# ViT tower on one core: embedding and second feed-forward layer exchange places in the tensor engine's order, with PSUM banks given out anew

## The diff under test

In rounds 2 to 5 the two tiles of the embedding move to the start of the round, ahead of the output projection, and the second feed-forward layer takes their two places in the middle of the round. Both embedded tiles now lie side by side in one bank and are read by one addition; both tiles of the output projection likewise. The scores of the two steps take banks 0 and 1 or 1 and 2 of a triple by the step's parity, and the value projection always uses bank `d0`. The first feed-forward layer's parts take `d3`, `d1`, `d0`. The transposes of the context of step `s1` go from behind the three first-layer products to behind the first one, and ScalarE copies their result (`c_out(s1)`) after the first GELU, not after the third. In rounds 6 and 7 the second feed-forward layer comes behind the output projection.

```diff
--- before.py
+++ after.py
@@ -138,13 +138,7 @@
         fold_ps = [s_ps, a_ps, v_ps[0], v_ps[1]]
 
         def qkv_bank(p, f):
-            if f == 2:
-                return v_ps[0] if v_early(p) else d_ps[0 if p else 1]
-            return d_ps[2 + f]
-
-        def v_early(p):
-
-            return 3 <= p < G - 1
+            return d_ps[0 if p else 1] if f == 2 else d_ps[2 + f]
 
         def qk_bank(p, blk):
 
@@ -155,8 +149,7 @@
 
         def score_banks(s):
 
-            first = 1 if s == 1 or (s % STEPS == 0 and s >= 2 * STEPS) else 0
-            return mid[:, first:first + 2]
+            return mid[:, s % STEPS:s % STEPS + 2]
 
         def attn_bank(s):
 
@@ -166,13 +159,15 @@
             return v_ps[1] if p >= 2 else d_ps[0]
 
         def embed_bank(a, t):
+            if a > 3:
+                return v_ps[0][:, t * E:(t + 1) * E]
             return v_ps[t] if a == 2 or (a, t) == (3, 0) else d_ps[t + (2 if a == 1 else 0)]
 
         def turned(bank, n):
             return bank[:].rearrange("p (c t) -> p c t", c=2)[:, :, 0:n]
 
         def ffn_bank(g, f):
-            return d_ps[(3, 2 if g == G - 2 else 0, 1)[f]]
+            return d_ps[((3, 2, 1) if g == G - 2 else (3, 1, 0))[f]]
 
 
         w_in = [sem(f"w_in{k}") for k in range(OC)]
@@ -346,8 +341,8 @@
                     pe.wait_ge(dve_sub, s)
                 if s == 1:
                     pe.wait_ge(dve_h, TILES * 3 + 1)
-                if s % STEPS == 1 and g >= 2:
-                    pe.wait_ge(dve_out, TILES * (g - 2) + 1)
+                if s % STEPS == 1 and 2 <= g < G - 2:
+                    pe.wait_ge(dve_h, TILES * (g + 3))
                 for piece in range(HSETS):
                     for j in range(4):
                         for r in range(2):
@@ -442,9 +437,6 @@
             def project_group(p, f):
                 pe.wait_ge(act_x1, p + 1)
                 pe.wait_ge(dve_lo, p + 1)
-                if f == 2 and v_early(p):
-                    pe.wait_ge(act_ct, 2)
-                    pe.wait_ge(dve_val, p)
                 if f < 2 and p == 0:
                     pe.wait_ge(dve_h, 2 * TILES)
                     pe.wait_ge(dve_cls_val, 1)
@@ -452,12 +444,12 @@
                     pe.wait_ge(act_qk, 3 - 2 * f)
                 if f == 0 and p == 1:
                     pe.wait_ge(dve_sub, 1)
-                if f == 0 and p == G - 1:
-                    pe.wait_ge(dve_sub, STEPS * p)
                 if f < 2 and p >= 3:
                     pe.wait_ge(dve_out, TILES * (p - 2))
-                if f == 2 and p >= 2 and not v_early(p):
-                    pe.wait_ge(dve_h2, TILES * (p - 1))
+                if f == 2 and p >= 2:
+                    pe.wait_ge(dve_val, p)
+                if f == 2 and p >= 3:
+                    pe.wait_ge(act_g, 3 * (p - 2))
                 if f < 2:
                     project(p, ((1, 0) if p else (0,), (2,) if p else (2, 1))[f]).then_inc(pe_qk, 1)
                 else:
@@ -470,8 +462,6 @@
                     pe.wait_ge(dve_h, TILES * 2 + 1)
                 elif a == 3:
                     pe.wait_ge(dve_val, 1)
-                elif a > 3:
-                    pe.wait_ge(dve_h2, TILES * (a - 3) + t + 1)
                 embed(a, t, embed_bank(a, t))
 
             def turn_group(p):
@@ -537,57 +527,56 @@
                 if i == 1:
                     c_transposes(0)
                     c_transposes(1)
+                steady = 2 <= i and emb
                 if prj:
                     turn_group(p)
-                if i >= 2:
-                    second_ffn(i - 2, 0)
-                if 2 <= i < G - 1:
-                    second_ffn(i - 2, 1)
+                if steady:
+                    for t in range(TILES):
+                        embed_group(a, t)
                 if d == 0:
                     pe.wait_ge(late_in, 16 * 3)
+                    pe.wait_ge(dve_h, TILES * a + 2)
+                elif i == G - 1:
+                    pe.wait_ge(act_g, 3 * d)
+                else:
+                    pe.wait_ge(act_g, 3 * d - 1)
                 pe.wait_ge(act_ct, STEPS * (d + 1))
-                pe.wait_ge(act_g, 3 * d)
+                for t in range(TILES):
+                    out_proj(d_ps[1][:, t * E:(t + 1) * E], cT[:, d % 2], t)
+                if i >= G - 2:
+                    pe.wait_ge(dve_sub, s0 + 1)
+                    second_ffn(i - 2, 0)
+                if i == G - 2:
+                    second_ffn(i - 2, 1)
+                p_transposes(s0)
+                if i >= 2 and prj:
+                    project_group(p, 2)
+                if steady:
+                    second_ffn(i - 2, 0)
                 if i == 1:
-                    pe.wait_ge(dve_val, 2)
-                out_proj(d_ps[0], cT[:, d % 2], 0)
-                if i == 1:
-                    pe.wait_ge(dve_h, TILES * a + 2)
-                out_proj(d_ps[1], cT[:, d % 2], 1)
-                p_transposes(s0)
-                if v_early(p):
-                    project_group(p, 2)
-                if emb and i >= 2:
-                    embed_group(a, 0)
-                elif prj:
                     project_group(p, 1)
                 pv(s0)
                 scores(s1)
-                if emb and i >= 2:
-                    embed_group(a, 1)
-                elif i == G - 2:
-                    project_group(p, 2)
-                elif i == G - 1:
+                if i == G - 2:
+                    project_group(p, 1)
+                elif i >= 2:
                     second_ffn(i - 2, 1)
-                if emb and i >= 2:
+                if steady:
                     turn_second(d)
                 c_transposes(s0)
-                if not emb:
-                    turn_second(d)
-                if emb and i >= 2:
-                    project_group(p, 1)
                 if i == 1:
                     project_group(p, 2)
+                if not steady:
                     turn_second(d)
-                if i == G - 2:
+                if steady:
+                    project_group(p, 1)
+                p_transposes(s1)
+                if prj:
                     project_group(p, 0)
-                p_transposes(s1)
-                if emb:
-                    project_group(p, 0)
-                if i == G - 1:
+                else:
                     pe.wait_ge(act_ct, s0 + 1)
                     out_proj(d_ps[0], cT[:, i % 2], 0)
-                if i != G - 2:
-                    pv(s1)
+                pv(s1)
                 pe.wait_ge(dve_lo2, d + 1)
                 if d == 0:
                     pe.wait_ge(pool_w, 1)
@@ -595,21 +584,12 @@
                     pe.wait_ge(act_qk, 3 * p + 1)
                 else:
                     pe.wait_ge(dve_out, TILES * d)
-                ffn1(d_ps[3], 0)
-                if i == G - 2:
-                    pv(s1)
-                if v_early(p):
-                    pe.wait_ge(dve_h, TILES * a + 1)
-                elif prj:
+                ffn1(ffn_bank(d, 0), 0)
+                c_transposes(s1)
+                ffn1(ffn_bank(d, 1), 1)
+                if prj:
                     pe.wait_ge(dve_val, p + 1)
-                if i == G - 1:
-                    c_transposes(s1)
-                ffn1(ffn_bank(d, 1), 1)
-                if emb:
-                    pe.wait_ge(dve_h, TILES * a + 2)
                 ffn1(ffn_bank(d, 2), 2)
-                if i < G - 1:
-                    c_transposes(s1)
                 if i == G - 1:
                     pe.wait_ge(dve_xn2, G)
                     turn(d_ps[0], xn2, 2, 0).then_inc(pe_t2, 1)
@@ -829,29 +809,29 @@
                     high_1(p)
                 exp(s0)
                 p_out(s0)
-                if i in (1, G - 2):
+                steady = 2 <= i and emb
+                if i == 1:
                     qk_out(p, 1)
                 exp(s1)
-                if not emb or i == 1:
-                    c_out(s0)
-                high_2(d)
-                if emb and i >= 2:
+                if i == G - 2:
+                    qk_out(p, 1)
+                if steady:
+                    high_2(d)
                     c_out(s0)
                     qk_out(p, 1)
-                if i == G - 2:
-                    qk_out(p, 0)
+                else:
+                    c_out(s0)
+                    high_2(d)
                 p_out(s1)
-                if emb:
+                if prj:
                     qk_out(p, 0)
                 if d == 0:
                     act.wait_ge(late_in, 16 * 3)
                 gelu(d, 0)
-                if i == G - 1:
-                    c_out(s1)
+                c_out(s1)
                 gelu(d, 1)
                 if i < G - 1:
                     gelu(d, 2)
-                    c_out(s1)
 
             act.wait_ge(pe_t2, G)
             high(xT2, d_ps[0], slice(GT, GT + P)).then_inc(act_x2, 1)
@@ -981,6 +961,26 @@
                     dve.wait_ge(pool_hb, a - 1)
```

(67 more changed lines are left out.)

## The program it belongs to

```python
w = jnp.einsum('po,eco->ecp', pinv, proj_weight.reshape(E, C, oh * ow)).reshape(E, C, ps, ps)
h = jnp.einsum('bcipjq,ecpq->bije', xp, w) + proj_bias          # 16 patches, E = 192
h = jnp.concatenate([cls_tok broadcast, h], axis=1)             # 17 tokens
q, k, v = layernorm(h) @ w_qkv + b_qkv                          # 12 heads of 16
h = h + softmax(q k^T / 4) v @ w_out + b_out
h = h + gelu(layernorm(h) @ in_weight + in_bias) @ out_weight   # 192 -> 768 -> 192
```

## The kernel as it stood

| | before |
|---|---|
| time, median of 3 runs | 223.36 us (222.96 to 223.83) |
| profiled execution, its own time | 225.24 us |
| profiled execution, span of the trace | 223.4 us |
| granted TensorE clock, mean | 0.991 |
| TensorE (PE) matmul busy | 204.6 us, 92% |
| VectorE (DVE) busy | 147.0 us, 66% |
| ScalarE (ACT) busy | 113.6 us, 51% |
| GpSimd (POOL) busy | 34.0 us, 15% |
| chain that ended last | PE 55%, ACT 19%, DVE 14%, issue 8% |

### Profiler output for the unedited kernel

One profiled execution on the slowest core, in us unless ns is written; L12 is line 12 of the kernel. 1 busy time (PEld: TensorE's weight loads), 2 busy tenths in 40 slices (PEclk: granted clock), 3 DMA queues, 4 the chain that ended last, 5 costly groups with the idle time before them and its releaser, 6 DMA issues.

```text
span 223.4 us, 6169 instructions
## 1 busy us (share of the span) xinstructions
PE 204.6 (92%) x2483; PEld 182.4 (82%) x2483; DVE 147.0 (66%) x416; ACT 113.6 (51%) x270; POOL 34.0 (15%) x42
## 2 busy tenths in 40 slices
PE   6999999888879899989998999899989898789994
PEld 3776999776779799979897989798978786779894
DVE  1002788982797787678766877687767768576634
ACT  0202044361538914891489138913893596366470
POOL 9000279300030011101110102010201000101000
PEclk9999999996999999999999999999999999999999
DMA  6999680642602532501220131002200130010011
GB/s 181 351 350 274 210 277 5 184 66 24 161 13 39 118 119 23 140 21 60 31 21 0 48 50 17 3 35 52 24 0 35 38 34 4 4 40 0 0 38 53
DMA packets 35964, 17.55 MB, mean 79 GB/s; under 512 B 28256, under 2 KB 33248, under 8 KB 35936
## 3 DMA queue, kind: packets, MB, share of 16 engines
q1 hardware_dynamic: 34464, 14.77, 25.9%
q10 hardware_dynamic: 1472, 2.38, 3.3%
HBM read 13.88 MB, written 3.27 MB: 77 GB/s over the span
## 4 chain that ended last, share of the span: by engine, by line
PE 55%; ACT 19%; DVE 14%; issue 8%; DMA 2%; POOL 1%; SPq 0%; DVEq 0%; ACTq 0%
PE mid L290 21%; PE d L290 20%; ACT pinv_s L757 7%; PE a_ps L290 5%; PE v L290 4%; ACT L757 3%; ACT gl_hi L761 2%; PE a_ps L371 2%; ACT qZ L690 2%; DMA pinv_s<-pinvt 2%; DVE st L884 1%; PE a_ps L394 1%; DVE xT L902 1%; ACT qT L690 1%; DVE smax L907 1%
## 5 line engine op out<-in xcount | busy, mean ns | idle before, releaser
L1158 POOL TENSOR_TENSOR rstd<-ve,mhalf 128x2 f32<-128x2 f32 (+1 forms) x18 | 12.8, 710 | 172.1 <-DVE ve L888 172.0
L1009 DVE TENSOR_TENSOR gl_lo<-pinv_s,gl_hi 128x512 fp32r<-128x512 f32 (+1 forms) x26 | 17.6, 681 | 24.7 <-ACT gl_hi L761 24.7
L290 PE MATMUL d<-xT,win_s 128*128 128x256 f32 x210 | 27.1, 284 | 1.1 <-DVE wt_s L1017 0.8
L290 PEld LDWEIGHTS d<-xT,win_s 128*128 128x128 f32 x210 | 25.3, 188 | 2.4 <-issue 1.0
L290 PE MATMUL d<-wf,x_s 128*128 128x192 f32 x144 | 25.9, 331 | 0.6 <-DVE wf L963 0.6
L667 ACT ACTIVATE pexp<-ssub 128x272 f32<-128x272 f32 x16 | 6.9, 429 | 35.7 <-DVE ssub L910 35.6
L290 PEld LDWEIGHTS d<-wf,x_s 128*128 128x128 f32 x144 | 23.1, 190 | 1.5 <-DVE wf L963 1.0
L757 ACT ACTIVATE pinv_s<-d,bin_s 128x256 f32<-128x256 f32 x42 | 17.4, 465 | 1.9 <-PE d L290 1.9
L290 PE MATMUL mid<-w_s,gl_hi 128*128 128x384 f32 x48 | 14.2, 369 | 4.0 <-ACT gl_hi L761 4.0
L761 ACT ACTIVATE gl_hi<-pinv_s 128x512 fp32r<-128x512 f32 (+1 forms) x26 | 16.2, 623 | 0.8
L674 ACT ACTIVATE pT<-a_ps 102x512 f32<-102x512 f32 x15 | 9.0, 597 | 14.7 <-PE a_ps L371 14.7
(11 more groups left out here) (141 smaller groups left out, 450.1 us busy)
## 6 DMA issues: line engine op xcount, KB each, us to landing
x_s<-xt SPq DMA_DIRECT2D x6, 768.0 KB, 6.1
wt_s<-wt SPq DMA_DIRECT2D x8, 288.0 KB, 4.4
x_s<-xt ACTq DMA_DIRECT2D x2, 768.0 KB, 5.9
v_dram<-wt_s SPq DMA_DIRECT2D x8, 192.0 KB, 2.0
vbd<-v_dram SPq DMA_DIRECT2D x96, 16.0 KB, 2.0
out_p<-wt_s SPq DMA_DIRECT2D x8, 192.0 KB, 1.9
pinv_s<-pinvt SPq DMA_DIRECT2D x8, 128.0 KB, 5.3
wqkv_raw<-w ACTq DMA_DIRECT2D x1, 576.0 KB, 4.0
```

What stands on the lines that cost most here:

```text
L290: return pe.matmul(out, lhsT, rhs, start=start, stop=stop)
L1009: dve.tensor_tensor(gl[1][:, at, cols], gl_raw[:, n % 2, 0:k * w].rearrange("p (c n) -> p c n", c=k), gl[0][:, at, cols].bitcast(F32), ALU ...
L1158: pool.tensor_tensor(rstd[:, ln, at:at + n], ve[:, ln, at:at + n], mhalf[:, 0:n], ALU.pow).then_inc(pool_rstd, 1)
```

## Forecast, written ahead of the run

TensorE was taken to bound the main loop, with regular waits on ScalarE's GELU chain. The terms -3.0 - 0.7 + 0.4 = -3.3 us gave 220.1 us, range 218.6 to 221.9.

## Measured

Run time went up by 1.6%.

| | before | after |
|---|---|---|
| time, median | 223.16 us | 227.26 us |
| all executions | 222.88 to 223.83 | 224.83, 227.04, 227.48, 227.74 |
| span of the trace | 223.4 us | 225.6 us |
| granted TensorE clock, mean | 0.991 | 0.977 |
| TensorE busy | 204.6 us, 92% | 206.4 us, 92% |

The changed kernel is slower: ratio 1.0156, 95% interval 1.0091 to 1.0221. The profiled execution of before took 225.24 us, above its median, so the spans differ by only 2.2 us where the medians differ by 4.1. Ratios leave out executions that took over 1.5% longer than the shortest of their kernel, and in the last experiment these are nine of the changed kernel's twelve, so medians of all executions stand beside the ratios here.

What follows compares the result with a forecast made beforehand.

Steps and rivals of the forecast that it cites:

- The embedding covers the wait for the GELU: Start of rounds 2 to 5: two embedding tiles cover TensorE's 0.75 us wait, 4 x 0.75 = 3.0 us less.
- 0.4 for new waits: Rounds 2 to 5: VectorE's order before the contexts of s0 and s1 adds 0.1 us a round, 0.4 us.
- no matmul is added or removed: TensorE's main loop: the change removes no matmul; no time was counted for it.
- The copy of the context between the GELUs: ScalarE, between first and second GELU: delays the GELU chain 0.5 us, no longer delays the exponential; some slack remains.
- Rounds 6 and 7 gain half of their old waits, 0.7 us: Rounds 6 and 7: only the output projection, 1.46 us, comes ahead; half their GELU waits go, 0.7 us less.
- The strongest way to the other side: Four rounds: VectorE work ahead of contexts makes TensorE wait over 1.1 us in each, about 225 us; chance of slower 0.07.

Runs made afterwards that it cites:

- the last experiment: Unaltered changed kernel beside the changed kernel with idle matmuls in the waits of rounds 6 and 7, one chip: 227.12 and 223.17 us; before 224.09 us.

## Looking back

### Why the prediction was wrong

The main cause of the loss: in rounds 6 and 7, which have no embedding to put into the gap, TensorE stands for 1.99 and 1.74 us where the kernel before waited 0.75 and 0.19, and behind these waits its granted clock falls to half. The forecast for these rounds was 0.7 us less. From round 6 to the end the profiled execution took 64.3 us, before 60.6. With the two waits left and filled with useless products the same stretch took 62.3 us at full clock, and with both waits taken away and nothing else changed 60.6. So of the 3.8 us that these rounds lost, 2.1 are the clock and 1.7 the waits.

The medians point the same way: the kernel without the two waits took 221.09 us and the clock stayed up; with the waits filled it took 223.17 us against 227.12 for the changed kernel on the same chip, so falls of the clock cost about 4 us in a typical execution. How much of that lies behind these two waits differs: 2.1 us in the first profiled execution, which had another fall in rounds 0 and 1, and 5.2 us in the second, which had none there.

**The embedding covers the wait for the GELU: right, with the size off.** Four rounds at 0.75 us, less 0.4 for new waits, 2.6 us in all, were forecast for rounds 2 to 5; they became 3.29 us shorter, and TensorE has no wait for the GELU's high half any more. The new waits there were 0.15 us a round, for the context of step s1, so the waits alone make 2.4 us. The rest was not in the sum; some of it is that the two embedded tiles take 3.90 us to the next product when they stand one behind the other, and took 2.06 + 2.05 apart. That no matmul is added or removed held too.

**The copy of the context between the GELUs: right for rounds 2 to 5.** It puts the second and third GELU back, by 0.34 us where 0.5 was forecast (the second starts 1.74 us behind the first, before 1.40). The exponential of round 6 ended 168.05 + 0.30 - 162.81 = 5.5 us after the round's first scores before, and 166.19 + 0.30 - 161.26 = 5.2 us after the change: no later. But both new waits at the end hang on the third GELU, so there the 0.34 us are part of them; no run takes this share away alone.

**Rounds 6 and 7 gain half of their old waits, 0.7 us: wrong, and the step that failed.** They lost 1.76 and 2.0 us in the traces. Their old waits were 0.75 and 0.19 us, not 0.75 each, so half of them would have been 0.5 us. The prediction looked at the GELU alone and did not ask whom the new banks make wait. The scores use three PSUM banks in turn, and the second feed-forward layer writes the first of them, bank 0. Before, the scores of step s0 stood in banks 1 and 2 there; now they stand in 0 and 1, and the layer must wait until VectorE has read them. VectorE gets to that only behind the low half of the last GELU: in round 6 the low half starts at 164.02, the maximum at 164.63, the subtraction at 165.24, then the layer at 165.88. In rounds 2 to 5 the embedding, 4 us, hides the same wait: in round 5 the subtraction started at 143.39, and the layer came only at 147.32. In round 7 the output projection waits for the third GELU, where the other rounds wait for the second; the kernel before had that condition too, but behind the second layer, and now the third GELU also ends 2.4 us after the round's scores, before 1.1. Both conditions stood in the diff in plain words. With only the banks of the scores put back in rounds 6 and 7 the kernel took 222.58 us against 223.99 for before on its chip, where the changed kernel had taken 227.26 against 223.16; the clock that did not fall there is part of this.

Even without the two waits these rounds gain nothing: the stretch takes 60.6 us as before, because TensorE then waits 1.48 us for the context and 1.11 us for the exponentials. That this kernel comes to 221.09 us, near the forecast of 220.1, is partly luck: rounds 2 to 5 give more than forecast, and rounds 6 and 7 nothing.

**The clock was taken to stay at full rate: wrong.** No term of the sum had it. Behind the waits of 1.99 and 1.98 us the windows show 0.50, and 1.00 in both places when the waits were filled. The Trainium skill, "TensorE: Matmul & The Clock Gate", section "HAM oscillation — how this bites in real kernels", tells that a wait between stretches of matmuls can throw the array back to its low clock, so that the next stretch starts slow. The traces agree with it in those two places; the page's waits are longer ones, for transfers, and here waits of 1.73 and 2.93 us also passed without a fall.

**The strongest way to the other side: the wrong place.** It named waits of over 1.1 us in each of the four inner rounds for contexts and exponentials, about 225 us. Those rounds lost nothing; the two at the end did.

**Start to round 2, +1.74 us, was not in the sum.** 0.97 us of it lie in round 1 (53.89 to 72.15 before, 54.66 to 73.89 after), where the earlier transposes of the context wait 0.63 us. The rest lies in round 0, which the change leaves in the same order; the first product with the values waited 1.53 us there, before 1.00. Both traces have a fall of the clock behind that wait. Most executions of before have none (18 of 23 at a mean clock of 0.997 or more on one chip, 12 of 19 on another), and the changed kernel's profiled execution on the second chip had none either: its wait was 0.45 us, and round 2 began at 71.08 us, not 73.89. So most of the +1.74 us goes with that execution; only the wait of 0.63 us can be put down to the change; it stands at 0.61 to 0.63 us in every trace of the changed kernel and its variants. Whether the changed kernel has the early fall more often than before stays open.

### What to carry to other kernels

When work is moved to cover a wait, look at the rounds that lack that work: the same reordering and the same banks apply there, with nothing to cover them. Read every new semaphore wait in a diff with the rows of the engine that must signal it, above all where a buffer is now filled by two kinds of work close together. A TensorE wait of two microseconds can cost more than its length: in one execution the falls behind waits of 1.98 and 1.73 us cost 5.2 us on top of the waits. Where such waits could not be removed, harmless products in them kept the clock up here.

### What the runs showed of the hardware

- When the clock falls differs. Behind the wait of 3.30 us that ended at 167.25, the window 166 to 168 us still has 1.00, the next 0.65 and 0.50. In the changed kernel's first trace it fell just before the wait of 1.99 us ended at 165.88: the window 165.6 to 165.8 us has 0.81, and from 165.8 it is 0.50.
- A wait does not always bring a fall. Waits of 1.73 and 2.93 us passed without one in two profiled executions, those of 1.98 and 1.99 us were followed by 0.50. Nine of twelve executions of the changed kernel had a mean clock of 0.977 or less, none 0.997.
- Shorter waits can be followed by one. In the eight profiled executions the first product with the values waited 0.96 to 1.53 us in four, all with a fall behind it, and 0.34 to 0.74 us in the other four, all without. Why so short a wait brings a fall there and longer ones elsewhere do not stays open.
- A fall can last: from 186 to 194 us at 0.50 in one execution, where TensorE went on to wait 0.93 us and 0.69 us; in another execution of the same kernel it was back at 1.00 by 190 us.
